# First-layer softmax: the negated, scaled row maximum out of one VectorE pass instead of two

## The chip, the cores and the metric

The kernel runs on one core of a Trainium2 chip. Its engines are TensorE (PE in the profile, its weight loads PEld), VectorE (DVE), ScalarE (ACT), GpSimd (POOL) and SyncE (SP, which issues the DMAs). Each engine works through its own list of instructions in order; semaphores hold an instruction until another engine has done its part. The metric is the device time of one execution in microseconds, lower is better.

## The reference, cut to what matters

A batch of 8 sequences of 256 tokens, 128 wide, goes through two layers, each an attention and a mixture of experts with a layer norm behind each. The change touches the softmax of the first attention alone. There each query sees 96 chosen keys per head (the 64 of its local window and 32 from an index), and

```
scale = (D_HEAD + D_ROPE) ** (-0.5)
scores = (jnp.einsum('bhld,bhlkd->bhlk', q_c, k_c) + jnp.einsum('bhld,blkd->bhlk', q_r, key_r)) * scale
attn = jax.nn.softmax(scores.astype(jnp.float32), axis=-1).astype(v.dtype)
out = jnp.einsum('bhlk,bhlkd->bhld', attn, v)
```

The softmax takes the largest score of a row off before the exponential: it is exp(scale * s - scale * max s), divided by its sum.

## The kernel before, in words

Each of the 8 sequences (r) passes five stages: early (keys and index scores), tile1 (second half of the index), queries (first attention), experts (first mixture of experts) and later (second attention and mixture). Three of these streams run at the same time for neighbouring sequences. The order in which each engine meets the steps of the stages is laid out once by `issue_order` and is the same on all engines; within it every engine keeps strictly to its list.

The stage queries has 16 units (u) of 16 queries, so 128 units in all. One unit goes through the engines as follows. TensorE gathers the far keys (`gather`, L704), VectorE turns them into `got` (`got_rows`, L1360), TensorE makes the scores of a unit in one PSUM bank (`scores0`, L713 near and L717 far), 128 rows (queries times heads) of 208 columns (80 near and 128 far). VectorE's `top_scores` follows: one pass at L1369 adds a mask (0 or -1e30) to the scores, writes the sum to `sc` and reduces it to the row maximum `top_s`; in the profile this is a CUSTOM_DVE_ANT_0 and behind it a DVE_READ_ACCUMULATOR2_ANT that writes the maximum out. Through `link_a` VectorE waits for its own semaphore, and a second instruction at L1372 multiplies the 128 maxima by -SCALE0 into `neg_top` and signals `sc_ok`. ScalarE's `exp0` (L1064) waits for `sc_ok`, computes exp(SCALE0 * sc + neg_top) into `probs` and the row sums into `total`. VectorE's `norm_probs` (L1376, L1377) divides, TensorE transposes the result (`turn_probs`, L727 to L730), ScalarE copies it (`probs_turned`, L1071), and TensorE multiplies by the values (`values0`, L740, L742).

`sc`, `neg_top` and `probs` have two buffers each, taken in turn by the unit's number; `top_s` has one. `top_scores` writes a buffer only after `exp0` of two units before has signalled `pr_e`. TensorE's `scores0` of the next unit waits for `sc_ok` of this one before it overwrites the score bank.

Between the units each engine has steps of the other streams in its list. Those that the text below names: on ScalarE the index scores' Relu (L1030), the Ln and Exp of the second attention's query and key norm (L1128, L1131, each with a load of a function table), the Exp and Ln of the query features (L988, L990); on VectorE the index comparison `hot_low` (L1351), the gating of the hidden layer (L1460); on TensorE the spreading of the gates (L805), the second expert product (L811), the spreading of the keys (L865) and the second attention's scores (L886).

Of the kernel before, what the change touches and what calls it, by code (L numbers as in the profile page):

```python
# [9 lines left out]
P = 128  # L10
# [4 lines left out]
TOPK, WIN0 = 96, 64  # L15
NR = TOPK - WIN0
FE = 2 * ROPE + LAT
UQ = 16
NU = S // UQ
AW = WIN0 + UQ  # L20
BW = 4 * NR
# [76 lines left out]
def layers(nc, x, consts, w, out, where):  # L98
    F, BF, U32 = mybir.dt.float32, mybir.dt.bfloat16, mybir.dt.uint32
    ACT, AX = mybir.ActivationFunctionType, mybir.AxisListType  # L100
    ctx = ExitStack()
    with ctx:
        def sb(name, shape, dt=F):
            return ctx.enter_context(nc.sbuf_tensor(name, shape, dt))
# [6 lines left out]
        def c(name, rows=P):  # L111
            return cst[0:rows, where[name][0]:where[name][1]]
# [80 lines left out]

        got = sb("got", [FE, 2, 4, BW])
        sc = sb("sc", [P, 2, AW + BW])
        top_s = sb("top_s", [P, 1])
        neg_top = sb("neg_top", [P, 2])
        probs = sb("probs", [P, 2, AW + BW])
        total = sb("total", [P, 2])
# [56 lines left out]
        ps = ctx.enter_context(nc.psum_tensor("ps", [P, 8, 512], F))  # L256
        GATH, SCO, TRN = 0, 1, 2
# [59 lines left out]
        sc_ok = signal("sc_ok", NU)  # L317
# [122 lines left out]
        def plain(eng):  # L440
            eng.sem_inc(passed, 1)
# [536 lines left out]
        def _(act):  # L978
# [81 lines left out]
            def exp0(r, u):  # L1060
                act.wait_ge(sc_ok.sem, sc_ok.at(r, u + 1))
                if r * NU + u > 1:
                    act.wait_ge(pt_ps.sem, pt_ps.at(r, u - 1))
                nc.scalar.activation(probs[:, u % 2], sc[:, u % 2], ACT.Exp, bias=neg_top[:, u % 2:u % 2 + 1], scale=SCALE0,  # L1064
                                     accum_out=total[:, u % 2:u % 2 + 1]).then_inc(pr_e.sem, 1)

            def probs_turned(r, u):
# [16 lines left out]
            def queries(r):  # L1084
                for u in range(NU + 2):
                    if u > 1 and u % 4 == 1:
                        heads_out(r, u // 4 - 1)
                    yield
                    if 0 < u <= NU:
                        probs_turned(r, u - 1)  # L1090
                    if u < NU:
                        exp0(r, u)
                    if u <= NU:
                        yield
                yield
                yield
# [99 lines left out]
        def _(dve):  # L1196
            V = nc.vector
# [39 lines left out]
            def chained(chain):  # L1237
                count = [0]

                def link(ins):  # L1240
                    count[0] += 1
                    ins.then_inc(chain, 1)
                    dve.wait_ge(chain, count[0])
                return link

            link_e, link_a, link_f, link_c = (chained(s) for s in (chain_e, chain_a, chain_f, chain_c))
# [117 lines left out]
            def top_scores(r, u):  # L1364
                dve.wait_ge(sc_ps.sem, sc_ps.at(r, u + 1))
                if r * NU + u > 1:
                    dve.wait_ge(pr_e.sem, pr_e.at(r, u - 1))
                plain(dve)
                link_a(V.tensor_tensor_reduce(out=sc[:, u % 2], in0=ps[:, SCO, 0:AW + BW],  # L1369
                                              in1=c("mask_first" if UQ * u < WIN0 else "mask_later"),  # L1370
                                              scale=1.0, scalar=-3e38, op0=ALU.add, op1=ALU.max, accum_out=top_s[:]))
                V.tensor_scalar(neg_top[:, u % 2:u % 2 + 1], top_s[:], -SCALE0, None, ALU.mult).then_inc(sc_ok.sem, 1)  # L1372

            def norm_probs(r, u):
                dve.wait_ge(pr_e.sem, pr_e.at(r, u + 1))
# [3 lines left out]
            def queries(r):  # L1379
                for u in range(NU + 1):  # L1380
                    if u > 0:
                        norm_probs(r, u - 1)
                    if u < NU:
                        got_rows(r, u)
                    yield
                    if u < NU:
                        top_scores(r, u)
                    yield
                yield
                dve.wait_ge(y_ps.sem, y_ps.at(r))  # L1390
                V.tensor_tensor(pre[:].rearrange("p t d -> p (t d)"), ps[:, TRN, 0:S],
                                xa[:, r % 2].rearrange("p t d -> p (t d)"), ALU.add).then_inc(y_ok.sem, 1)
                dve.wait_ge(y_ok.sem, y_ok.at(r))
                yield from layer_norm(link_a, r, 0, pre, x1, a_var, a_rstd, x1_ok)
                yield
# [218 lines left out]
SCALE0 = float((DH0 + ROPE) ** -0.5)  # L1614
# [51 lines left out]
```

## Time and profile before

| | us |
|---|---|
| median of 3 runs | 1414.76 |
| lowest and highest run | 1414.15 and 1418.06 |
| profiled execution, device time | 1414.82 |
| its span, first to last instruction | 1413.0 |
| TensorE busy | 1115.1 |
| VectorE busy | 806.1 |
| ScalarE busy | 602.3 |

The span is the time from the first to the last instruction of the profiled execution; 1.8 us of its device time lie around it. Busy times are sums over the whole span, in which several streams run beside each other, so no engine's sum is the time. The chain view goes back from the last instruction to what released each step, and gives each piece of the span to one instruction.

### The profile page before, as it was taken

To read this page: it belongs to the slowest core of one execution; us is meant where nothing else is said; L and a number is where in the kernel's file an instruction comes from. 1 tells how busy PE (TensorE), PEld (TensorE's weight loads), DVE (VectorE), ACT (ScalarE), POOL (GpSimd) and SP (SyncE) were. 2 spreads that over 40 slices of the span, in tenths; PEclk is the share of its full clock that TensorE was granted. 3 is DMA by queue.
4 is the path that set the end of the run, shared out by engine and by line. 5 is a ranking of instruction groups with operands and counts; after the bars stand their busy time and mean duration, and the time that the engine had idled before them with its cause. 6 is when DMAs were issued, how large, how long until landed. Compare 5 with 4: busy or idle time off the path is not lost.

```text
span 1413.0 us, 20225 instructions
## 1 busy us (share of the span) xinstructions
PE 1115.1 (79%) x7072; PEld 692.9 (49%) x7072; DVE 806.1 (57%) x2916; ACT 602.3 (43%) x1454; POOL 88.8 (6%) x132
## 2 busy tenths in 40 slices
PE   3489789879878888879878798879888798768454
PEld 2255466446644555546654455536554466335211
DVE  2645466667476655757466655657456674545532
ACT  1533333655245541655246441555236542443241
POOL 0100100020001100020000100020000100000000
PEclk9556589678868686877878697777777698679655
DMA  5100000010001000010000100010000000000000
GB/s 160 53 1 24 34 1 1 24 34 1 1 4 57 1 1 5 19 40 1 1 5 24 34 1 5 2 57 1 1 5 23 31 1 1 4 1 0 4 0 4
DMA packets 11868, 23.62 MB, mean 17 GB/s; under 512 B 4285, under 2 KB 8990, under 8 KB 9974
## 3 DMA queue, kind: packets, MB, share of 16 engines
q1 hardware_dynamic: 11766, 22.32, 5.3%
q8 instruction: 57, 0.93, 0.3%
q14 instruction: 45, 0.37, 0.1%
HBM read 21.13 MB, written 1.18 MB: 16 GB/s over the span
## 4 chain that ended last, share of the span: by engine, by line
PE 64%; DVE 19%; ACT 10%; issue 5%; SPq 1%; POOL 0%; DMA 0%; DVEq 0%; POOLq 0%; ACTq 0%
PE ps L704 8%; PE ps L811 4%; PE ps L791 4%; PE ps L792 3%; PE ps L730 3%; PE ps L713 3%; PE ps L717 3%; PE ps L617 3%; PE ps L904 3%; PE ps L893 3%; PE ps L740 3%; PE ps L886 2%; PE ps L742 2%; PE ps L601 2%; PE ps L727 2%
## 5 line engine op out<-in xcount | busy, mean ns | idle before, releaser
L1064 ACT ACTIVATE probs<-sc,neg_top 128x208 f32<-128x208 f32 x128 | 59.8, 467 | 187.9 <-DVE neg_top L1372 187.9
L1360 DVE TENSOR_TENSOR got<-ps,rank_turn 96x512 f32<-96x512 f32 x128 | 87.5, 683 | 69.3 <-PE ps L704 69.0
L1369 DVE CUSTOM_DVE_ANT_0 sc<-ps,cst 128x208 f32<-128x208 f32 x128 | 47.7, 373 | 134.1 <-PE ps L717 132.1
L704 PE MATMUL ps<-idx_rows,k_split 96*96 96x512 bf16 (+1 forms) x288 | 111.9, 511 | 2.2 <-DVE idx_rows L1341 2.2
L1071 ACT ACTIVATE probsT<-ps 128x384 f32<-128x384 f32 x128 | 62.6, 489 | 111.7 <-PE ps L730 111.3
L1161 ACT ACTIVATE pr<-ps 128x512 f32<-128x512 f32 x160 | 86.6, 593 | 49.5 <-PE ps L893 47.4
L1424 DVE SCALAR_TENSOR_TENSOR th<-th,ps 128x256 f32<-128x256 f32 x112 | 47.0, 420 | 70.4 <-ACT th L1109 69.6
L791 PE MATMUL ps<-xfT,w 128*128 128x256 f32 x224 | 82.2, 452 | 0.0
L811 PE MATMUL ps<-w,hid 128*128 128x128 f32 x448 | 79.2, 331 | 0.0
L811 PEld LDWEIGHTS ps<-w,hid 128*128 128x128 f32 x448 | 67.3, 230 | 14.0 <-issue 13.5
L1109 ACT ACTIVATE th<-ps 128x256 f32<-128x256 f32 x112 | 42.8, 383 | 72.3 <-PE ps L792 72.2
L792 PE MATMUL ps<-xfT,w 128*128 128x256 f32 x224 | 73.2, 411 | 0.0
L530 POOL TENSOR_TENSOR rstd<-var_e,cst 128x2 f32<-128x2 f32 x32 | 22.2, 701 | 804.8 <-DVE var_e L1256 804.8
L704 PE MATMUL ps<-hot_low,k_split 128*96 128x512 bf16 x192 | 69.0, 480 | 0.0
L713 PE MATMUL ps<-keysT,q_near 64*128 64x80 f32 x256 | 68.0, 352 | 0.0
L740 PE MATMUL ps<-probsT,lat_win 80*32 80x128 f32 x256 | 61.6, 330 | 7.9 <-ACT probsT L1071 7.9
L742 PEld LDWEIGHTS ps<-probsT 128*32 128x32 f32 x1024 | 63.8, 129 | 3.1
L717 PE MATMUL ps<-got,q_far 96*32 96x128 f32 x1024 | 64.5, 331 | 0.9 <-DVE got L1360 0.9
L704 PEld LDWEIGHTS ps<-idx_rows,k_split 96*96 96x96 bf16 (+1 forms) x288 | 42.1, 160 | 44.5 <-issue 36.5
L730 PE MATMUL ps<-cst,got 32*128 32x32 f32 x512 | 63.7, 250 | 0.0
L742 PE MATMUL ps<-probsT 128*32 128x32 f32 x1024 | 62.6, 212 | 0.0
L730 PEld LDWEIGHTS ps<-cst,got 32*128 32x128 f32 x512 | 48.6, 160 | 28.3 <-issue 28.3
(260 smaller groups left out, 2214.8 us busy)
## 6 DMA issues: line engine op xcount, KB each, us to landing
idx_rows<-idx_dram SPq DMA_DIRECT2D x8, 1024.0 KB, 4.8
idx_rows<-idx_dram SPq DMA_DIRECT2D x8, 768.0 KB, 5.0
w<-in_w SPq DMA_DIRECT2D x3, 896.0 KB
xa<-in_x SPq DMA_DIRECT2D x8, 128.0 KB, 4.0
out<-fin SPq DMA_DIRECT2D x8, 128.0 KB, 1.8
cst<-in_consts SPq DMA_DIRECT2D x1, 626.0 KB
wpj<-in_wpj SPq DMA_DIRECT2D x1, 352.0 KB
q_far<-in_turns SPq DMA_DIRECT2D x2, 136.0 KB
```

The lines of the kernel that those rows point to most:

```text
L704: last = nc.tensor.matmul(ps[0:FE, GATH, :], k_split[0:rows, r % 2, k, kt, :], hot[0:rows, col:col + UQ * NR], start=(i == 0), stop=(i == ...
L713: nc.tensor.matmul(ps[:, SCO, 0:AW], q_near[:, u, :], keysT[:, r % 2, ws(u):ws(u) + AW], start=True, stop=True)
L717: last = nc.tensor.matmul(ps[32 * k:32 * k + 32, SCO, AW:AW + BW], q_far[:, u, 32 * k:32 * k + 32], got[:, u % 2, k, :], start=True, stop= ...
L730: last = nc.tensor.transpose(ps[:, TRN, 2 * P + k * LAT:2 * P + (k + 1) * LAT], got[2 * ROPE:FE, u % 2, k, :], ident[2 * ROPE:FE, 2 * ROPE ...
L740: nc.tensor.matmul(o, lat_win[:, r % 2, u, :], pt[0:AW, 0, :], start=True, stop=False, skip_group_check=True)
L742: last = nc.tensor.matmul(o[:, 32 * k:32 * k + 32], pt[:, 2, k * LAT:(k + 1) * LAT], pt[:, 1, 32 * k:32 * k + 32], start=False, stop=(k == ...
L791: nc.tensor.matmul(bank[:, 0:S], w1[:, k, :], xfT[:], start=True, stop=True)
L792: nc.tensor.matmul(bank[:, S:2 * S], w2[:, k, :], xfT[:], start=True, stop=True).then_inc(up_ps.sem, 1)
L811: last = nc.tensor.matmul(ps[:, B0, t * D:(t + 1) * D], hid[:, b, t * P:(t + 1) * P], w3[:, b, :], start=(b == NGB and t == 0), stop=(b == ...
L1071: nc.scalar.activation(probsT[:, u % 2].rearrange("p k n -> p (k n)"), ps[:, TRN, 0:3 * P], ACT.Copy).then_inc(pt_ok.sem, 1)
L1161: nc.scalar.activation(pr[:, i % PRS, :], ps[:, C0 + i % 2, :], ACT.Exp, scale=SCALE1)\
L1360: V.tensor_tensor(got[:, u % 2].rearrange("f k (q n) -> f (k q) n", n=NR), ps[0:FE, GATH, :].rearrange("f (q n) -> f q n", n=NR), rank_tur ...
```

## The change

The pass at L1369 now adds the mask, multiplies the sum by -SCALE0, and reduces with the minimum, starting from 3e38. So `sc` holds the masked scores times -SCALE0, and the reduced value is the least of these, which is -SCALE0 times the largest masked score: it is written to `neg_top` at once and signals `sc_ok`. The second instruction and the wait between the two are gone, and so is the tile `top_s`. `exp0` multiplies `sc` by -1.0 in place of SCALE0. Nothing else is different.

```
@@ layers
-        top_s = sb("top_s", [P, 1])
@@ exp0
-                nc.scalar.activation(probs[:, u % 2], sc[:, u % 2], ACT.Exp, bias=neg_top[:, u % 2:u % 2 + 1], scale=SCALE0,
+                nc.scalar.activation(probs[:, u % 2], sc[:, u % 2], ACT.Exp, bias=neg_top[:, u % 2:u % 2 + 1], scale=-1.0,
@@ top_scores
-                link_a(V.tensor_tensor_reduce(out=sc[:, u % 2], in0=ps[:, SCO, 0:AW + BW],
-                                              in1=c("mask_first" if UQ * u < WIN0 else "mask_later"),
-                                              scale=1.0, scalar=-3e38, op0=ALU.add, op1=ALU.max, accum_out=top_s[:]))
-                V.tensor_scalar(neg_top[:, u % 2:u % 2 + 1], top_s[:], -SCALE0, None, ALU.mult).then_inc(sc_ok.sem, 1)
+                V.tensor_tensor_reduce(out=sc[:, u % 2], in0=ps[:, SCO, 0:AW + BW],
+                                       in1=c("mask_first" if UQ * u < WIN0 else "mask_later"),
+                                       scale=-SCALE0, scalar=3e38, op0=ALU.add, op1=ALU.min,
+                                       accum_out=neg_top[:, u % 2:u % 2 + 1]).then_inc(sc_ok.sem, 1)
```

## Rows read from the trace of the kernel before

**Rows 1.** Page: busy time, share, instructions; then the chain's shares by engine.

```profile
PE 1115.1 (79%) x7072; PEld 692.9 (49%) x7072; DVE 806.1 (57%) x2916; ACT 602.3 (43%) x1454; POOL 88.8 (6%) x132
...
PE 64%; DVE 19%; ACT 10%; issue 5%; SPq 1%; POOL 0%; DMA 0%; DVEq 0%; POOLq 0%; ACTq 0%
```

**Rows 2.** Waits, whole span: who waited for whom, us in total, times, longest.

```profile
ACT probs L1064 <- DVE neg_top L1372: 187.9, 122, 6.5
```

**Rows 3.** Groups of VectorE: tiles, shapes, count, busy us, mean ns, idle before.

```profile
L1369 DVE CUSTOM_DVE_ANT_0 sc<-ps,cst 128x208 f32<-128x208 f32 x128 | 47.7, 373 | 134.1 <-PE ps L717 132.1 <-DVE gate L1439 1.5 <-DVE rank_in L1283 0.2
...
L1372 DVE TENSOR_SCALAR neg_top<-top_s 128x1 f32<-128x1 f32 x128 | 19.7, 154 | 4.5
```

**Rows 4.** Chain, start us and us: its first and last piece on L1372.

```profile
77.33 0.15 DVE neg_top L1372
...
1244.93 0.17 DVE neg_top L1372
```

**Rows 5.** Chain near 574 us, with the exponential next.

```profile
573.41 0.38 DVE sc L1369
573.78 0.02 DVE top_s L1369
...
573.83 0.16 DVE neg_top L1372
...
574.01 0.56 ACT probs L1064 x2
```

**Rows 6.** Waits, whole span: where TensorE stands behind such a stretch.

```profile
PE ps L865 <- DVE k_terms L466: 27.4, 10, 8.7
PE ps L886 <- ACT pr L1161: 22.1, 11, 3.0
PE ps L727 <- DVE probs L1377: 20.9, 14, 3.4
```

**Rows 7.** Timeline near 640 us, VectorE: start us, us, instruction.

```profile
640.32 0.08 DVE L1369 DVE_READ_ACCUMULATOR2_ANT top_s<- 128x1 f32 x1
640.43 0.15 DVE L1372 TENSOR_SCALAR neg_top<-top_s 128x1 f32<-128x1 f32 x1
640.50 1.28 DVE L1351 TENSOR_SCALAR hot_low<-idx_rows,cst 128x4096 bf16<-128x4096 bf16 x1
```

**Rows 8.** Timeline near 623 us, VectorE: the same kind of pass elsewhere.

```profile
623.11 0.29 DVE L1478 CUSTOM_DVE_ANT_0 att<-x 128x128 f32<-128x128 f32 x1
...
623.33 0.08 DVE L1478 DVE_READ_ACCUMULATOR2_ANT ssx<- 128x1 f32 x1
623.33 0.29 DVE L1478 CUSTOM_DVE_ANT_0 att<-x 128x128 f32<-128x128 f32 x1
```

**Rows 9.** Timeline near 698 us: a unit ahead of the gating.

```profile
697.71 1.16 PE L811 MATMUL ps<-w,hid 128*128 128x128 f32 x8
...
698.13 0.15 DVE L1372 TENSOR_SCALAR neg_top<-top_s 128x1 f32<-128x1 f32 x1
698.20 0.68 DVE L1460 TENSOR_TENSOR hid<-hid,ps 128x512 f32<-128x512 f32 x1
...
698.93 0.39 PE L805 MATMUL ps<-gateT,owner_b 24*128 24x256 bf16 x2
```

**Rows 10.** Windows, four sequences: us, busy (instructions) by engine, granted clock, DMA.

```profile
734.40:894.80 160.40, 134.69 (x880) 84.88 (x879) 99.35 (x361) 74.28 (x181) 11.15 (x16) 0.78 0.05 14
894.80:1058.50 163.70, 137.22 (x881) 86.58 (x881) 99.47 (x363) 74.30 (x181) 11.15 (x16) 0.76 0.05 14
573.80:734.40 160.60, 134.84 (x881) 84.91 (x880) 99.46 (x362) 74.29 (x181) 11.14 (x16) 0.78 0.04 14
410.20:573.80 163.60, 137.19 (x880) 86.55 (x879) 99.41 (x363) 74.30 (x181) 11.14 (x16) 0.76 0.05 14
```

**Rows 11.** Windows: one 24 us stretch of a 160.4 us and a 163.7 us sequence.

```profile
842.40:866.40 24.00, 21.24 (x146) 15.14 (x143) 10.43 (x31) 4.12 (x11) 0.70 (x1) 0.72 0.00 1
1002.80:1026.80 24.00, 21.32 (x117) 14.95 (x115) 9.77 (x30) 3.25 (x9) 0.70 (x1) 0.57 0.01 1
```

## The prediction

> **What bounds the kernel now.** I read the page first. TensorE is busy for 79% of the span, VectorE for 57%, and the chain that ended last runs on TensorE for 64%, on VectorE for 19% and on ScalarE for 10% [rows 1]. So no engine is full; the time is a single thread through engines that hand over to each other, and only what lies on that thread counts. Then I read the waits: the exponential of the first softmax waited 122 times for the instruction that the change removes, 187.9 us in total [rows 2]. That row tempts to a large number, but those are waits for the whole train of events that ends with that instruction; its own share is its duration. The groups of VectorE give it: 128 times 154 ns, 19.7 us, behind a pass of 373 ns [rows 3]. The reader is to see that 19.7 us is busy time of an engine with 43% idle, so it is a ceiling far from the gain. The view that decides is the chain, read stretch by stretch for L1372: it has 33 pieces there, the first at 77.33, the last at 1244.93 us [rows 4]. Of the 128 units 33 thus lie on the thread, and 95 end with their exponential early enough that something else was later; those I cost at nothing. What hides them is mostly the list of TensorE, which has other streams' matmuls ahead of the transposes that want the probabilities; without that cover they would be worth what the 33 are.
>
> **The change, part by part.** It removes one VectorE instruction of 154 ns per unit and the wait in front of it; it moves the signal to ScalarE onto the accumulator read of the pass; it alters a constant in the exponential and the kind of the reduction. It adds no wait, no DMA, no instruction, and passes nothing over a queue: the guard of the two buffers (the wait for the exponential of two units before) stands in front of the pass as it did. So nothing new is queued behind anything.
>
> *Price of a piece with the exponential next.* Near 574 us the accumulator read ends at 573.80 (573.78 and 0.02), the removed instruction runs from 573.83, the exponential starts at 574.01 [rows 5]. ScalarE starts 0.02 us behind the end of its releaser there (573.99 to 574.01); with the accumulator read as releaser that is 573.82. Gain 0.19 us. I count 18 such pieces: 7 ahead of the Ln and Exp of the second attention's norm, 6 ahead of the query features, 5 others. What is late next? Behind these stretches TensorE stands and waits, up to 8.7 us for the key terms and up to 3.0 us for the second attention's exponentials [rows 6], so the next cover is far. In three of the 5 others the thread comes back to TensorE after only about 0.1 us of idle; there I take 0.1 for two that share one such place and 0.1 for the third. Sum: 15 x 0.19 + 0.2 = 3.05 us.
>
> *Price of a piece with VectorE's own next instruction behind it.* Near 640 us the accumulator read starts at 640.32, the removed instruction at 640.43, the next one at 640.50 [rows 7]. What follows an accumulator read directly is shown by the other pass of this kind: there the next instruction starts together with it, at 623.33 [rows 8]. So the index comparison could start at 640.33 (gain 0.17), or, if it keeps the 0.07 us that it has to its predecessor's start now, at 640.39 (gain 0.11). I take 0.15, nearer to the row that shows the same pair. There are 10 such pieces, 8 ahead of the index comparison and 2 ahead of other steps of that stream. Behind the eight TensorE waits for the normalised probabilities, up to 3.4 us [rows 6], so all of it arrives: 1.5 us.
>
> *Price of a piece ahead of the gating.* Near 698 us the gating starts at 698.20 and releases L805 at 698.93, but TensorE has been busy with L811 until 698.87 (697.71 and 1.16) [rows 9]. Only 0.06 us of idle are left to win; TensorE's list is next. There are 5 such pieces, with idles of this order up to 0.15 us: 0.3 us.
>
> Sum: 3.05 + 1.5 + 0.3 = 4.85 us. Ceiling: 33 x 0.19 = 6.3 us, where nothing is late next.
>
> *The pass itself.* No row shows a minimum with a scale. The nearest rows are the same operation with a sum of products, 0.29 us for 128 elements [rows 8], and with mask and maximum, 0.373 us for 208 [rows 3]: 83 ns for 80 more elements, 1.04 ns each, whatever the operation. I take no change; a reason for cheaper is not in sight either. The exponential takes a scale before and after, and I take no change there.
>
> The rows also bear on a rule. In [rows 8] an accumulator read lets the next instruction start at once, and in [rows 5] the wait between the two instructions costs 0.03 us, the instruction itself the rest. The Trainium skill, "VectorE: DVE Perf Modes", section "Rules for kernel authors", says of chained VectorE operations not to fuse for speed, since the pipeline is flushed after each anyway, and to cut the count of operations, not the semaphores. By its first half the sum would be nothing; by its second, which the rows support, the removed instruction is the gain and the removed wait is not.
>
> **Clock.** TensorE's granted clock has the levels 1.2 and 2.4 GHz, and it turns the even pattern into steps. Four sequences with the same work (880 or 881 matmuls, 99.4 us of VectorE, 74.3 of ScalarE) take 160.4, 160.6, 163.6 and 163.7 us, at a mean clock of 0.78 and 0.76 [rows 10]. In one 24 us stretch the short one has 0.72 and 146 matmuls, the long one 0.57 and 117 [rows 11]. TensorE had been idle for parts of a few us before, in both. So a shift of a few tenths of a us, which is what the change makes (about 0.6 us per sequence), can move a sequence by 3.1 us (163.65 - 160.5) either way. That makes the range wide around a sum that is narrow.
>
> **The rivals.** (a) All sequences short: the steps ahead of the long ones' low stretch come earlier and the two long sequences become like the two short: 2 x 3.1 = 6.2 us, 1408.6; with the 4.85 us on top 1403.8. For it: the two kinds differ in nothing but the clock. Against: nothing in the rows says that earlier is the good side. (b) The lead is lost: where TensorE works at 1.2 GHz behind a gained 0.2 us and the clock rises when it did before, more of the work falls under the low level. If half of the 4.85 us is lost the time is 1412.4, if all 1414.8. For it: much of the thread's TensorE work sits in low stretches. (c) Slower: the earlier steps leave TensorE a longer idle in the stretch of [rows 11], so that the low level lasts longer. Each sequence that changes from short to long costs 3.1 us, so two more outweigh the sum; with three more (the two short ones and the last full one) it is 1410.0 + 9.3 = 1419.3. For it: the two long sequences exist already. (d) The minimum with a scale is a dearer pass: from 0.15 to 0.19 us more per pass the gain is gone, and twice that gives some 1420. Against it: the rate is the same for both forms in the rows. (e) The flush behind the pass holds the next instruction as long as the removed one did, so that the change doesn't do what it says: 1414.8. Against it [rows 8]; this is the first half of the rule of the skill, named above.
>
> **How the numbers follow.** The profiled execution took 1414.82 us, 1.8 more than its span, and stands at the median of 1414.76, so the sum applies to it unshifted: 1414.8 - 4.85 = 1410.0. Chances: the sum arrives within 1.5 us 0.38; (a) 0.25; (b) 0.17; (c) 0.14; (d) 0.03; (e) 0.03. About 0.3% (4.2 us) is what a measurement can tell from no change, so faster is below 1410.5 and slower above 1419.0. Faster: 0.22 of the first case and (a), 0.47. Same: the rest of the first, 0.16, (b), (e), and 0.04 of (c) with one or two more long sequences: 0.40. Slower: 0.10 of (c) and (d): 0.13. The range goes from 1403.8, the low end of (a), to 1417.5, which takes in (b) and two more long sequences (1416.2) and leaves out three.
>
> **What would show it right or wrong.** Right: no L1372; the pass at 373 ns and 82 ns for its read; the exponential 0.02 to 0.04 us behind that read; the index comparison starting within 0.03 us of the read's start; VectorE busy 19.7 us less; the stretches from pass to probabilities 0.19 us shorter. The rows of clock by sequence tell the cases apart: all at 160 us or below is (a), unchanged lengths with later exponentials hidden are (b), more sequences at 163.6 is (c). A pass of 0.5 us or more would be (d). Wrong would be above all the count of 33: if the thread leaves these units after a first gain, the sum ends early; and the step that counts the clock as neutral.

## The result and the profile after

| | before | after |
|---|---|---|
| median, us (4 runs each, one beside the other) | 1416.41 | 1379.71 |
| lowest and highest, us | 1414.15 and 1427.10 | 1376.96 and 1380.38 |
| profiled execution, device time, us | 1414.82 | 1376.96 |
| its span, us | 1413.0 | 1375.2 |
| mean granted clock of TensorE | 0.756 | 0.799 |

The ratio after to before is 0.9734, with a 95% interval from 0.9698 to 0.9771. The kernel became 37 us faster, where the sum said 4.85 us; the time lies below the predicted range. Where executions of a version lie more than 1.5% above its fastest one, the ratio leaves them out, while the medians given here and below count all.

The page of the changed kernel: busy us, share and instructions of each engine, and the chain's shares by engine. These lines answer to [rows 1].

```profile
PE 1073.0 (78%) x7072; PEld 673.2 (49%) x7072; DVE 786.8 (57%) x2788; ACT 602.3 (44%) x1454; POOL 88.8 (6%) x132
...
PE 65%; DVE 18%; ACT 10%; issue 5%; SPq 1%; POOL 0%; DMA 0%; DVEq 0%; POOLq 0%; ACTq 0%
```

VectorE is busy for 19.3 us less, with 128 instructions less: the removed work, as forecast. The line that was not forecast is TensorE's. It executes the same 7072 matmuls and is busy for 42.1 us less (1115.1 to 1073.0). The same work took less time, which is a matter of the clock: 0.756 to 0.799.

The groups of VectorE for the changed lines, with count, busy us, mean ns (to set beside [rows 3]):

```profile
L1368 DVE CUSTOM_DVE_ANT_0 sc<-ps,cst 128x208 f32<-128x208 f32 x128 | 47.6, 372 | 123.5 <-PE ps L716 121.3 <-DVE gate L1438 1.5 <-DVE rank_in L1282 0.2
...
L1368 DVE DVE_READ_ACCUMULATOR2_ANT neg_top<- 128x1 f32 x128 | 10.5, 82 | 0.0
```

The minimum with a scale takes what the maximum took (372 and 373 ns). Next the waits (who waited for whom, us, times, longest), beside [rows 2] and [rows 6]:

```profile
ACT probs L1063 <- DVE neg_top L1368: 161.7, 120, 6.4
PE ps L864 <- DVE k_terms L465: 27.4, 10, 8.7
PE ps L885 <- ACT pr L1160: 21.0, 11, 2.8
PE ps L726 <- DVE probs L1376: 16.5, 15, 3.2
```

The wait of the exponential fell by 26.2 us and is still 161.7 us long: most of that row never belonged to the removed instruction.

**The step itself, at unit 14.** The chain of the changed kernel (start us, us, what) around the unit 14 whose pass starts at 733.70:

```profile
733.70 0.38 DVE sc L1368
734.07 0.02 DVE neg_top L1368
734.09 0.02 issue
734.12 0.56 ACT probs L1063 x2
734.68 0.30 ACT q_low L987
...
739.71 0.39 PE ps L885 x2
```

The exponential starts 0.03 us behind the end of the accumulator read; in [rows 5] it was 0.21 us (573.80 to 574.01). In VectorE's timeline of the same place (start us, us, instruction) the next operation starts together with the accumulator read:

```profile
734.00 0.08 DVE L1368 DVE_READ_ACCUMULATOR2_ANT neg_top<- 128x1 f32 x1
734.00 0.42 DVE L1291 TENSOR_SCALAR q_low<-ps 128x256 f32<-128x256 f32 x1
```

So the mechanism holds, and its sizes can be followed to TensorE. From the start of the pass to TensorE's first matmul behind the thread, in one sequence of each kernel (the other steady sequences, those between the second cut and the last one below, show the same within 0.02 us):

| unit | before, us | after, us | gained |
|---|---|---|---|
| 14 (to the second attention's scores) | 757.92 to 764.11: 6.19 | 733.70 to 739.71: 6.01 | 0.18 |
| 11 (to the spreading of the keys) | 733.96 to 744.38: 10.42 | 709.81 to 720.04: 10.23 | 0.19 |
| 1 (to the transposes of the probabilities) | 800.52 to 805.86: 5.34 | 773.43 to 778.59: 5.16 | 0.18 |

**Where 37 us came from.** I cut both executions at the start of unit 11's pass in each sequence and read the span between cuts, and in it the time at the low level of the clock (1.2 GHz), added up from the trace's records of the granted clock:

| from cut to cut | before: us (low, us) | after: us (low, us) | gained |
|---|---|---|---|
| start to the first | 135.7 (81.9) | 129.4 (34.1) | 6.3 |
| sequence 0 to 1 | 111.9 (42.3) | 109.4 (37.5) | 2.5 |
| 1 to 2 | 162.2 (73.8) | 157.1 (61.4) | 5.1 |
| 2 to 3 | 163.6 (78.5) | 156.9 (61.4) | 6.6 |
| 3 to 4 | 160.5 (71.7) | 157.0 (61.4) | 3.5 |
| 4 to 5 | 160.5 (71.7) | 157.0 (61.4) | 3.5 |
| 5 to 6 | 163.6 (78.5) | 157.0 (61.4) | 6.6 |
| 6 to 7 | 156.9 (71.7) | 153.3 (61.4) | 3.6 |
| behind the last | 198.1 (118.9) | 198.1 (111.9) | 0.0 |

The gains add up to the 37.8 us between the spans, but for rounding, and the low time falls from 689 to 552 us. The six sequences from the cut of 1 to that of 7 give 28.9 us of it. In each of them three pieces of the thread (units 1, 11 and 14) are shorter, by 0.55 us together, which makes 3.3 us; the other 25.6 us go with 12 us, 17 us or 10 us less at the low level. The 8.8 us ahead of them (6.3 and 2.5) can't be put to the change alone. The versions 12, 13 and 14 below have the changed kernel's instructions up to a place behind the second cut, and they reach that cut at 245.5, 242.0 and 245.6 us, where the changed kernel does at 238.8; 15, which has those of the kernel before, reaches it at 245.1, where that kernel does at 247.6. Equal instructions thus differ by up to 6.8 us there, with other low stretches. The pass that is the second cut, in VectorE's timeline of the changed kernel, of 13 and of 14, where the added instructions begin at 265.92 and 268.90 us:

```profile
238.79 0.38 DVE L1368 CUSTOM_DVE_ANT_0 sc<-ps,cst 128x208 f32<-128x208 f32 x1
241.97 0.37 DVE L1372 CUSTOM_DVE_ANT_0 sc<-ps,cst 128x208 f32<-128x208 f32 x1
245.59 0.38 DVE L1372 CUSTOM_DVE_ANT_0 sc<-ps,cst 128x208 f32<-128x208 f32 x1
```

The windows view of two sequences of after (us, busy time and instructions of PE, PEld, DVE, ACT, POOL, then the granted clock) shows how alike they have become; set them beside [rows 10]:

```profile
552.80:709.80 157.00, 130.29 (x881) 83.02 (x880) 97.14 (x346) 74.25 (x181) 11.16 (x16) 0.80 0.05 15
709.80:866.80 157.00, 130.29 (x881) 83.07 (x880) 97.02 (x346) 74.28 (x181) 11.15 (x16) 0.80 0.05 14
```

One place shows how 0.2 us of thread becomes more. TensorE's timeline behind unit 14, before (the bracket is the idle time ahead, with what ended it):

```profile
764.11 0.39 PE L886 MATMUL ps<-qT,kT 64*128 64x512 bf16 x2 [2.98 <-ACT pr L1161]
...
769.64 0.63 PE L740 MATMUL ps<-probsT,lat_win 80*32 80x128 f32 x2
```

and after:

```profile
739.71 0.39 PE L885 MATMUL ps<-qT,kT 64*128 64x512 bf16 x2 [2.80 <-ACT pr L1160]
...
744.72 0.39 PE L739 MATMUL ps<-probsT,lat_win 80*32 80x128 f32 x2
```

In both TensorE stood idle (2.98 and 2.80 us), ran for about a microsecond at the full level and then fell to the low one (from 765.1 and 741.0 us). The windows of what followed, before:

```profile
765.10:768.50 3.40, 3.40 (x21) 1.16 (x23) 1.75 (x6) 2.12 (x7) 0.84 (x1) 0.50 0.00 0
768.50:771.90 3.40, 3.40 (x22) 1.44 (x15) 3.04 (x10) 0.40 (x2) 2.55 (x5) 0.50 0.01 2
```

and after:

```profile
741.00:744.40 3.40, 3.40 (x22) 0.88 (x22) 2.29 (x6) 2.18 (x6) 1.53 (x3) 0.50 0.00 0
744.40:747.80 3.40, 3.40 (x36) 2.33 (x35) 2.76 (x10) 1.76 (x4) 1.86 (x3) 1.00 0.00 0
```

TensorE is busy without a gap in all four. Before, the clock is 0.50 in both stretches; after, it is back at 1.00 in the second, and 36 matmuls fit where 22 did. The same matmul (L740, L739) comes 5.53 us behind the restart before and 5.01 us after: the 0.18 us saved ahead of the restart became 0.7 us there. The next such place is unit 1's. Before, the 20.5 us from 792.6 are all low:

```profile
792.60:799.40 6.80, 6.17 (x27) 4.80 (x27) 4.45 (x13) 3.58 (x7) 1.93 (x3) 0.50 0.00 0
799.40:806.20 6.80, 4.38 (x27) 2.19 (x26) 5.44 (x12) 5.11 (x18) 0.00 (x0) 0.50 0.00 1
806.20:813.00 6.80, 6.80 (x39) 5.03 (x37) 5.86 (x38) 3.12 (x9) 0.00 (x0) 0.51 0.01 2
```

After, there is a stretch near the full level in the middle:

```profile
768.20:771.60 3.40, 3.40 (x16) 2.59 (x15) 2.64 (x8) 1.79 (x5) 0.86 (x1) 0.51 0.00 0
771.60:775.00 3.40, 2.40 (x21) 1.36 (x19) 2.27 (x5) 3.17 (x5) 0.00 (x0) 0.98 0.00 0
775.00:785.20 10.20, 8.29 (x49) 6.26 (x50) 9.27 (x44) 6.13 (x24) 0.00 (x0) 0.51 0.01 3
```

### The profile page after: what moved, and what is told of

Read it like the earlier page. It is cut to its first block, busy times and chain, and to the rows that moved or that the text cites. A ratio compares the mean times of both kernels' runs of the same rounds, so it can differ in the third digit from the quotient of the medians.

```text
span 1375.2 us, 20097 instructions
## 1 busy us (share of the span) xinstructions
PE 1073.0 (78%) x7072; PEld 673.2 (49%) x7072; DVE 786.8 (57%) x2788; ACT 602.3 (44%) x1454; POOL 88.8 (6%) x132
## 4 chain that ended last, share of the span: by engine, by line
PE 65%; DVE 18%; ACT 10%; issue 5%; SPq 1%; POOL 0%; DMA 0%; DVEq 0%; POOLq 0%; ACTq 0%
PE ps L703 8%; PE ps L790 5%; PE ps L810 5%; PE ps L791 4%; PE ps L729 3%; PE ps L712 3%; PE ps L716 3%; PE ps L903 3%; PE ps L892 3%; PE ps L616 3%; PE ps L739 3%; PE ps L885 2%; PE ps L741 2%; PE ps L600 2%; PE ps L726 2%
## 5 line engine op out<-in xcount | busy, mean ns | idle before, releaser
L1063 ACT ACTIVATE probs<-sc,neg_top 128x208 f32<-128x208 f32 x128 | 59.8, 467 | 161.7 <-DVE neg_top L1368 161.7
L703 PE MATMUL ps<-idx_rows,k_split 96*96 96x512 bf16 (+1 forms) x288 | 108.7, 499 | 1.9 <-DVE idx_rows L1340 1.9
L810 PE MATMUL ps<-w,hid 128*128 128x128 f32 x448 | 72.7, 312 | 0.0
L739 PE MATMUL ps<-probsT,lat_win 80*32 80x128 f32 x256 | 59.5, 320 | 13.6 <-ACT probsT L1070 13.6
L810 PEld LDWEIGHTS ps<-w,hid 128*128 128x128 f32 x448 | 61.5, 213 | 12.3 <-issue 11.9
L703 PE MATMUL ps<-hot_low,k_split 128*96 128x512 bf16 x192 | 64.0, 450 | 0.0
```

The source lines that it names most:

```text
L703: last = nc.tensor.matmul(ps[0:FE, GATH, :], k_split[0:rows, r % 2, k, kt, :], hot[0:rows, col:col + UQ * NR], start=(i == 0), stop=(i == ...
L739: nc.tensor.matmul(o, lat_win[:, r % 2, u, :], pt[0:AW, 0, :], start=True, stop=False, skip_group_check=True)
L810: last = nc.tensor.matmul(ps[:, B0, t * D:(t + 1) * D], hid[:, b, t * P:(t + 1) * P], w3[:, b, :], start=(b == NGB and t == 0), stop=(b == ...
```

## Experiments

A "sequence" is again the span between two cuts at unit 11's pass; "..." in a code cut stands for what is shortened. Theory A says that the thread through units 1, 7, 11 and 14 (the ones that lie on the chain in the steady sequences, those from the second cut on) made the gain, theory B that it came from VectorE's whole list; both then have to say what the clock does. From experiment 5 on, A stands for a time that the clock's low stretches carry, B for a clock that only looks on. The medians of the kernel before beside these experiments lie between 1413.65 and 1416.33 us; the changed kernel was not measured again beside them.

**1. The new form on the thread only.**

```
-                link_a(V.tensor_tensor_reduce(... op1=ALU.max, accum_out=top_s[:]))
-                V.tensor_scalar(neg_top..., top_s[:], -SCALE0, ...)
+                if u in (1, 7, 11, 14):  # one pass, exponential with scale -1.0
+                    V.tensor_tensor_reduce(... op1=ALU.min, accum_out=neg_top...)
+                else:                    # both instructions, as before
```

> The one-pass form in the units 1, 7, 11 and 14 of every sequence alone, which are the units that the chain of the kernel before passes through in its even sequences; the other twelve keep the pass and the second instruction. Theory A (the shorter thread moves TensorE's work against its clock, and the gain is TensorE time at 2.4 instead of 1.2 GHz): nearly all of the gain, 1376 to 1386 us, sequences of 157 us. Theory B (VectorE's list as a whole is shorter by 128 instructions, and many small waits off the thread close): a quarter of the gain, some 1407 us. Sum of the prediction without a clock: some 1411 us.

Measured: 1396.99 us, ratio 0.9875 [0.9858, 0.9891]. Two of its sequences in the windows view:

```profile
724.20:881.20 157.00, 130.31 (x881) 82.98 (x879) 98.76 (x357) 74.14 (x181) 11.15 (x16) 0.80 0.05 15
881.20:1038.20 157.00, 130.31 (x881) 82.97 (x880) 98.75 (x358) 74.13 (x181) 11.16 (x16) 0.80 0.05 14
```

They are those of after in length, clock and TensorE's busy time, with 1.7 us more of VectorE. With the thread in the new form, the twelve other units are worth nothing in a steady sequence. The time itself lies between the two theories, above A's 1386 and below B's 1407. The profiled executions are 21.3 us apart: 3.6 us to the first cut (133.0 and 129.4 in after) and 2.0 to the second, 8.5 in the first full sequence (165.6 and 157.1) and 7.0 behind the last cut (205.1 and 198.1). Whether the twelve units make these, or the start that differs with equal instructions too, is not shown.

**2. The complement: the new form in the twelve other units** (the same edit, with `u not in (1, 7, 11, 14)`).

> The complement: the one-pass form in the twelve other units, the two instructions in 1, 7, 11 and 14. Theory A: no gain, 1412 to 1418 us, sequences of 160 to 164 us as before. Theory B: three quarters of the gain, some 1390 us.

Measured: 1425.04 us, ratio 1.0068 [1.0048, 1.0089]: slower by 0.7%, with 96 instructions less. Four sequences in a row (2 to 6) take 163.8 or 163.9 us, 81.9 of them low:

```profile
574.50:738.40 163.90, 138.25 (x881) 86.92 (x880) 97.69 (x351) 74.27 (x181) 11.13 (x16) 0.75 0.04 14
```

Theory B falls. Theory A's range is missed as well, by 7 us: units that the chain doesn't pass are not without effect, since with the old form on the thread they move the low stretches, here for the worse.

**3. The new form in unit 14 only** (`u in (14,)`).

> The one-pass form in unit 14 alone, whose exponential stands ahead of the query features and TensorE's longest wait of that stretch (2.99 us). Theory A: the wait becomes 0.19 us shorter, the stretch at 1.2 GHz behind it falls from 6.8 to 3.4 us in six sequences, 1.7 us each or more: 1400 to 1406 us. Theory B: one sixteenth of the gain, some 1412 us.

Measured: 1406.78 us, ratio 0.9939 [0.9920, 0.9958]. The sequences of one execution take 168.6, 157.4, 160.2, 167.0 and 157.7 us, with the same work in each. The time is 0.8 us above theory A's range. Unit 14 alone brings some sequences near 157 us and doesn't keep them there.

**4. Matmuls in front of a wait, in the kernel before.** Sixteen matmuls into an unused bank, for TensorE to be busy while it waits behind unit 14.

```
+                    if a == 0 and i in (4,):
+                        for _ in range(16):
+                            nc.tensor.matmul(ps[:, C2, 0:256], ident_b[:], hide[:]..., start=True, stop=True)
                     if i >= 2:
                         pe.wait_ge(e_ok.sem, e_ok.at(r, first(a) + i))
```

> The kernel before with both instructions, and 16 additional matmuls (256 columns each, into a bank that nobody reads then) in the second attention's TensorE list ahead of the wait of L886 for the exponentials, where TensorE is idle for 2.99 us. Their results are overwritten; nothing is left out. Theory A: TensorE keeps 2.4 GHz behind that wait, the 6.8 us low stretch is gone or halved in six sequences: 1390 to 1405 us, although TensorE has 128 matmuls more. Theory B: no gain, 1414 us or up to 10 us slower.

Measured: 1417.05 us, ratio 1.0015 [1.0001, 1.0030]. The place was wrong, as the timeline of TensorE shows: the matmuls stand ahead of another wait than the long one, at a time when there was other work.

```profile
759.22 1.92 PE L885 MATMUL ps<-hide,ident_b 128*128 128x256 bf16 x16
761.07 0.39 PE L890 MATMUL ps<-qT,kT 64*128 64x512 bf16 x2
...
765.74 0.39 PE L890 MATMUL ps<-qT,kT 64*128 64x512 bf16 x2 [1.14 <-ACT pr L1165]
```

They pushed TensorE's work into the wait, whose idle time fell from 2.98 to 1.14 us. The low stretch of 6.8 us behind it stayed, from 766.7 on. Theory A's 1390 to 1405 us were missed, with the matmuls in the wrong place: one shorter idle is not enough, and the experiment tells nothing more.

**5 and 6. Three waits filled, in the kernel before and in the changed one.** 28 matmuls ahead of the wait for the query features, 32 ahead of the wait for the second mixture's last step (`dn_ok`), 14 ahead of the waits for the attention's output; they write banks that are free there.

```
+                if t == 1 and k == 0:  # 28 times, ahead of the wait for the query features
                 if r > 1:
+                    # 32 times, ahead of the wait for dn_ok
+                # 14 times, ahead of the wait for att_ok
+                    # each time:
+                    nc.tensor.matmul(ps[:, B1 or C2, 0:256], ident_b[:], hide[:]..., start=True, stop=True)
```

> The kernel before with matmuls added on TensorE ahead of three waits, into banks that nobody uses then (nothing left out): 28 of 256 columns ahead of the wait for the second half's near queries, 32 ahead of the wait for the expert output (early stage from the third sequence on), 14 ahead of each wait for the second attention's normalised heads. They fill idle of 2 to 5 us. Theory A (the steps come from TensorE's clock): the granted clock rises above 0.80, the time falls although TensorE does more, 1330 to 1400 us. Theory B (the clock is an onlooker): 1414 us or up to 20 us slower.

> The changed kernel with the same added matmuls. Theory A: with the clock held in both, the difference to the filled kernel before comes down towards the sum of the prediction, 4 to 12 us instead of 35. Theory B: the difference stays near 35 us.

Measured: 1368.93 us, ratio 0.9688 [0.9617, 0.9759], and 1354.12 us, ratio 0.9548 [0.9511, 0.9585]; mean clock 0.834 and 0.839, low time 455 and 434 us. More work made both faster, so the clock and not the amount of work carries tens of us in this kernel. The two are 14.8 us apart, not 37 and not the 4 to 12 that theory A gave. The clock isn't held in either, and the 14.8 us can't be taken for the price of the change.

**7. The changed kernel with the old pair of instructions in unit 14 alone** (`u != 14`).

> The changed kernel with the two instructions put back in unit 14 alone, eight instructions in all, 0.19 us on the thread in each sequence. By the sum alone: 1.2 us slower than the changed kernel, 1381 us. Theory A: the low stretch behind that unit gets its 6.8 us back, and a sequence moves from 157.0 to 160 us or more: 1390 to 1412 us.

Measured: 1418.41 us, ratio 0.9935 [0.9903, 0.9967]. Its executions range from 1396.96 to 1429.56 us; the five that the ratio counts have a median of 1407.25. In the profiled execution, the longest of the ten, the sequences alternate:

```profile
574.20:737.90 163.70, 138.63 (x881) 86.85 (x880) 97.31 (x348) 74.33 (x181) 11.15 (x16) 0.75 0.05 14
737.90:905.30 167.40, 140.82 (x880) 88.59 (x879) 97.30 (x347) 74.67 (x181) 11.15 (x16) 0.73 0.04 14
```

Eight instructions of 0.15 us, 1.2 us by the sum, cost 17 us in the best execution and 27.5 in the median of those five. In the profiled execution more of the sequence is at the low level (81.9 and 88.7 us, against 61.4); no other of its executions has a trace.

**8. The kernel before with the second instruction twice.**

```
                 link_a(V.tensor_tensor_reduce(...))
+                link_a(V.tensor_scalar(top_s[:], top_s[:], 1.0, None, ALU.mult))
                 V.tensor_scalar(neg_top..., top_s[:], -SCALE0, ...)
```

> The kernel before with one more instruction of the removed kind in every unit (a product by 1.0 of the 128 maxima, with its wait), which adds to every unit what the change takes away. By the sum alone: 5 to 6 us slower, 1420 us. Theory A: steps, the sequences at 163.8 us or the next step above, 1425 to 1445 us; a time below the kernel before would also be of this kind.

Measured: 1413.88 us, ratio 0.9993 [0.9969, 1.0018], so the same as before, with a thread that is 5 us longer by the sum. In the profiled execution the sequences from cut 2 to cut 6 take 161.4 and then three times 160.4 us, these with 68.3 us at the low level, against 160.5 and 163.6 with 71.7 and 78.5. There, added work went with less low time. If the sum's 5 us arrived, the clock gave about as much back, which no run shows apart; the response to a shift has no fixed sign.

**9 and 10. Six waits filled.** The edit of 5 and 6, and 18 matmuls ahead of the second attention's scores at the right wait (`i == 6`), 8 ahead of the transposes of unit 1 (there the wait for the probabilities now stands behind that for `pt_ok`, in all units), 10 ahead of the wait for `o1_ok`.

> The kernel before with the matmuls of the first filled kernel and more: 18 ahead of the wait of the second attention's fourth score pair for the exponentials, 8 ahead of unit 1's wait for the normalised probabilities, 10 ahead of the wait for the second half's heads. Nothing left out. Theory A: a clock above 0.86, 1345 to 1370 us. If the clock is not what matters, no faster than the first filled kernel, 1369 us or more.

> The changed kernel with the same matmuls. Theory A: 1335 to 1355 us, and the difference to the filled kernel before, 14.8 us with fewer fills, comes nearer to the 4.85 us of the sum: 4 to 12 us. Theory B: the difference stays at 15 us or returns to 35.

Measured: 1358.98 us, ratio 0.9500 [0.9441, 0.9559], with executions of 1336.93, 1350.18, 1367.78 and 1384.99 us, of which the ratio counts the two shortest and the profile shows the longest; and 1312.26 us, ratio 0.9257 [0.9218, 0.9296]. Two sequences of the second:

```profile
530.20:673.60 143.40, 128.54 (x1015) 85.61 (x1014) 96.68 (x346) 73.66 (x181) 11.14 (x16) 0.94 0.05 16
673.60:820.10 146.50, 131.86 (x1015) 88.40 (x1014) 96.68 (x347) 73.56 (x181) 11.15 (x16) 0.92 0.05 16
```

Here 134 matmuls more per sequence take 10 to 14 us off it: the clock is 0.92 to 0.94, and low time in the whole span 326 us. This is the fastest version of the study, 67 us ahead of the changed kernel. The difference between the two, 46.7 us by the medians and some 34 by the ratios, missed the 4 to 12 us of theory A. In its profiled execution the kernel before has the same matmuls and sequences of 149 to 164 us, so the clock was not held there. The executions of the two that are nearest in mean clock, 1336.93 us at 0.878 and 1311.43 us at 0.876, are still 25.5 us apart: the mean over the span doesn't tell the time, and the pair doesn't isolate the sum.

**11. One wait filled, in the changed kernel** (only the 32 matmuls ahead of `dn_ok`).

> The changed kernel with the 32 matmuls ahead of the wait for the expert output alone, where TensorE is idle for 4.8 us in every sequence and a low stretch of 10.2 us follows. Theory A: that stretch goes in six sequences, up to 5 us each: 1350 to 1372 us. Theory B: 1379 us or more.

Measured: 1447.44 us (1425.17 to 1456.69), against 1413.65 of the kernel before beside it: each of its four executions is slower than the medians of both kernels, by 45 to 77 us against the changed one. Theory A, with 1350 to 1372 us, failed. The filling did what it should where it stands, by the timeline of TensorE:

```profile
722.44 3.67 PE L626 MATMUL ps<-hide,ident_b 128*128 128x256 bf16 x32
727.04 0.44 PE L600 MATMUL ps<-cst,xa 128*128 128x128 f32 x2 [0.94 <-DVE preb L1466]
```

That idle time was 4.81 us in the changed kernel, and TensorE runs on at the full level behind it. But the sequence as a whole, in the windows view, is the longest of all:

```profile
572.70:743.50 170.80, 145.03 (x913) 92.26 (x912) 97.22 (x347) 74.51 (x181) 11.16 (x16) 0.75 0.04 13
```

Low stretches at other places have grown: 20.5 us behind unit 11 in place of 13.7, 20.5 us in place of 13.7 late in the sequence (114 and 106 us behind the cut), and 85.3 us in the whole sequence in place of 61.4. So a stretch won at one place went with longer ones at others; that it shifted the sequence against them is a reading that no run separates.

**12. The same 0.15 us at another place of the thread, in the changed kernel**: one VectorE instruction per sequence, linked as the removed one was, in the second attention (ahead of L1499 of the changed kernel).

```
+                if a == 0:
+                    link(V.tensor_scalar(spare[:], eps[:], 1.0, None, ALU.mult))
```

> The changed kernel with one more VectorE instruction of 0.15 us and its wait, once per sequence, at the start of the second attention's global query rotation: on the thread, but outside the first softmax (it writes a tile that nobody reads). By the sum: 8 x 0.19 = 1.5 us, 1381 us. Theory A: the sequences leave 157.0 us for another length and the time is off by far more than the sum, 1388 to 1420 us; unit 14 put back did this.

Measured: 1397.20 us, ratio 0.9890 [0.9864, 0.9916], 17.5 us above the changed kernel for 1.5 us of the sum. The sequences are 162.8, 157.1, 163.4, 157.4, 157.0 us. In the profiled executions, 19.3 us apart, 6.7 us lie ahead of the second cut and so ahead of the first added instruction (at 250.04 us); nearly all of the rest is in two sequences, with 77.9 and 81.9 us low in place of 61.4. So it need not be the softmax: 0.15 us at another place of the thread comes with longer sequences of the same kind as in 7.

**13 to 16. One single delay, early on.** What was open: is 157.0 us a length that belongs to the changed kernel, or luck in the moment at which its sequences meet the clock's changes? Four or ten linked instructions (0.7 or 1.8 us) ahead of unit 14's pass, in sequence 1 alone, in both kernels.

```
+                if r == 1 and u == 14:
+                    for _ in range(4):  # or 10
+                        link_a(V.tensor_scalar(spare[:], eps[:], 1.0, None, ALU.mult))
```

> The changed kernel with the same single delay of some 0.7 us in sequence 1 only. Theory O: the sequences behind it stay at 157.0 us, time 1379.7 + 0.7 = 1380.4. Theory P: some or all of them leave 157.0 us, and the time is 3 us or more above.

> The changed kernel with ten linked multiplications (some 1.8 us) at the same single place. Theory O: 1379.7 + 1.8 = 1381.5, sequences behind it at 157.0 us. Theory P: other lengths behind it.

Measured: 1385.33 us, ratio 0.9760 [0.9731, 0.9789], and 1389.17 us, ratio 0.9802 [0.9778, 0.9825]. The sequences of the first from sequence 1's cut on:

```profile
242.00:405.70 163.70, 136.97 (x881) 86.66 (x879) 97.61 (x349) 74.26 (x181) 11.13 (x16) 0.76 0.05 14
405.70:573.10 167.40, 141.12 (x881) 88.65 (x880) 97.15 (x347) 74.58 (x181) 11.14 (x16) 0.73 0.05 14
573.10:730.30 157.20, 130.28 (x881) 83.06 (x879) 97.09 (x346) 74.21 (x181) 11.14 (x16) 0.80 0.05 14
730.30:887.30 157.00, 130.26 (x881) 83.01 (x879) 97.06 (x345) 74.23 (x181) 11.14 (x16) 0.80 0.05 15
```

Two sequences are longer, and then the old length is back and stays. (This execution took 1397.46 us, the longest of its four; the shortest took 1380.05.) It was 3.2 us behind the changed kernel's profile at the second cut already, ahead of the delay, so the two can't be put to the delay alone. With ten instructions it is one sequence, of 159.3 us, and then 157.0:

```profile
245.60:404.90 159.30, 131.58 (x881) 83.74 (x881) 98.55 (x355) 74.48 (x181) 11.15 (x16) 0.80 0.05 14
404.90:561.90 157.00, 130.25 (x881) 83.03 (x880) 97.02 (x346) 74.37 (x181) 11.15 (x16) 0.80 0.05 15
```

> The kernel before with one single delay: four linked VectorE multiplications of [128,1] (0.18 us each, some 0.7 us) ahead of unit 14's pass in sequence 1 only; every later instruction is unchanged. Theory O (the order and work of a sequence select its low-clock stretches): the sequences behind it stay at 160.5 and 163.6 us, time 1414.8 + 0.7 = 1415.5. Theory P (the point of time at which a sequence meets the clock's changes selects them): the kernel before, shifted once, can fall into other lengths, also into the 157.0 us of the changed kernel; then the time moves by 3 us or more, either way.

> The kernel before with ten linked multiplications (some 1.8 us) at the same single place. Theory O: 1414.8 + 1.8 = 1416.6, sequences behind it at 160.5 and 163.6 us. Theory P: other lengths behind it, and other ones than with four.

Measured: 1420.27 us, ratio 1.0024 [1.0011, 1.0038], and 1420.49 us, ratio 1.0022 [1.0010, 1.0035]. Behind the delay the sequences take 168.8, 160.6, 160.8, 163.2, 163.8 us and 165.6, 163.7, 160.6, 163.6, 160.6 us: the first of each holds the delay, the others are, but for one of 163.8, those that the kernel before has anyway, in another order, and never 157.0.

So the changed kernel returns to 157.0 us from a disturbed start (13, 14, and also 1 and 12), and the kernel before, disturbed, doesn't find it. Theory O holds for the lengths, but the four measured medians are 4 to 8 us above the times that it gave. With the changed kernel they are 5.6 and 9.5 us above its median for a delay of 0.7 and 1.8 us, but this is not shown to be the price of the delay: with ten instructions, 6.8 of the 12.6 us between the profiled executions lie ahead of it, where the instructions are the same. That sequences directly behind a disturbance behave as theory P says fits 13, but the start that differed is a rival, and these runs leave it open.

## Why the prediction was wrong

**Right.** The price of a piece: 0.18 and 0.19 us in the stretches of units 14 and 11, against 0.19 forecast, and 0.18 in that of unit 1, ahead of the index comparison, against 0.15. What follows an accumulator read starts with it (734.00 and 734.00), as [rows 8] said, so rival (e) falls. By the first half of the rule of the Trainium skill ("VectorE: DVE Perf Modes", "Rules for kernel authors") the gain would have been nothing, and the stretches speak for its second half, fewer operations. The pass costs what it did (372 ns), so (d) falls. VectorE's busy time fell by 19.3 us (19.7). The 95 units off the chain, put at nothing, are worth nothing in a steady sequence where the thread has the new form (experiment 1); where it has the old one they are not (2). Of the 128 units 27 lie on the chain in place of 33, unit 7's having left it in the steady sequences. The price ahead of the gating, 0.3 us in all, no run measured by itself. "Faster" was the likeliest outcome (0.47), and it came true mostly by luck: it was forecast from the sum and from 6.2 us of rival (a), and most of the gain came from elsewhere.

**Wrong: the step that counts the clock as neutral.** The prediction itself named it as a place where it could fail. In the six steady sequences 3.3 of 28.9 us are the shorter thread, and 25.6 came with less time at the low level, the term that was put at zero, and at most at 6.2 us in rival (a). The 8.8 us ahead of them belong to a start that differs with equal instructions too. Two readings failed there:

- The two lengths in [rows 10] were taken for the only ones. So the best case was "both long sequences become short", 160.5 us. The runs show more of them: about 157.0, 160.4, 163.8 and 167.4 us for the same matmuls, and with added ones 143.4, 146.5, 150, 153 and 170.7 us. The changed kernel went below the 160.4 us of the short ones seen before.
- A sequence that changes its length was taken for an accident that befalls one or two of them. But in some versions they repeat each other: where the low stretches of a sequence fall in the same places as in the one ahead, all the steady ones or the last of them have one length (157.0 in after and experiment 1, 160.4 in 8, 163.8 in 2, 170.7 in 11), and the change made all six shorter. In others they don't (the kernel before, 3, 7 and 12).

[Rows 11] was read rightly: 0.57 or 0.72 in the same stretch. What did not follow from it was the sign. That stayed open in the prediction ("nothing in the rows says that earlier is the good side"), and it stays open now: earlier work on VectorE is better by 37 us in all units and worse by 0.7% in twelve of them (2), and a later thread is worse by 17 us in 12 and no worse in 8. Rival (a) was the nearest in kind and too small; (c), the slower side, has the lengths that experiment 2 shows, 163.8 us; the longer idle that it gave as the reason was not looked for.

**What stays open.** Why a given shift selects a given length: no run shows that beyond the fact that some versions have one and return to it. Why the first 240 us differ between versions whose instructions are the same there. And what the change is worth with the clock held: the filled pairs were meant to show it, and the clock wasn't held in them.

## What to carry to other kernels

In a kernel of streams that wait for each other, a mean clock that differs between sequences of equal work is a term of the sum with its own range, and here it was several times the rest (25.6 us beside 3.3 in the steady sequences): give it more width than the difference of the two lengths that one profile happens to show. A gain of a few tenths of a us on the thread can't be told from its neighbours by one timing: the same edit in four, one or twelve of the units gave 0.9875, 0.9939 and 1.0068, so compare the clock and the low time by sequence before crediting the idea, and compare versions first where their instructions are still the same: here they were up to 6.8 us apart there. Where TensorE idles often for some us, matmuls of no use ahead of those waits can be worth more than what is saved in instructions (1312.26 us with six waits filled), but only measured as a set: one wait filled alone cost 68 us in the median.

## What was not expected of the hardware

A kernel with more work was faster by 67 us (experiment 10 against the changed kernel), and one with 192 matmuls more (22 us of busy time in all) slower by 68 us (11), both by the medians. Sequences of equal work came back to the same length within 0.1 us, four in a row (157.0 in 14), and also behind two of 163.7 and 167.4 us (13). Ahead of any added instruction, versions with equal lists reached the second cut between 238.8 and 245.6 us. And TensorE, busy without a gap in both kernels behind unit 14, was at 1.2 GHz for 6.8 us in one and for 3.4 us in the other, after idle times of 2.98 and 2.80 us.
